# Second token group of a decoder layer: normalised in step 0, transposed in step 2

### What does this kernel compute?

```python
# attention on x: 16 heads of 64, with a norm of its own in front
x = ln(x + attn(ln_affine(x), Wq, Wk, Wv, Wo))
# cross attention: x is the memory's query side; 16 heads of 8, key bias b, length mask
x = ln(x + xattn(ctx, x, b, seq_len))
# 8 experts of 128 -> 256 -> 128, the best 2 of a softmax router, silu(g) * u
x = ln(x + moe(x, router_w, gate_w, up_w, down_w))
```

### Which lines change?

Group 1 is normalised at the end of step 0 and not of step 1, ahead of that step's reciprocal on VectorE. Its transposes, XTF and XTh come in step 2 and not 3, XTl in step 3 and not 4. The ring of banks deals "xt" of group 1 three places earlier.

```diff
-NORM_STEP = (None, 1, 7, 10)
-SETUP = {3: [("xt", 1)], 8: [("xt", 2)], 14: [("xt", 3)]}
+NORM_STEP = (None, 0, 7, 10)
+SETUP = {2: [("xt", 1)], 8: [("xt", 2)], 14: [("xt", 3)]}
```

### Where does the old version spend its time?

The page is one execution under the profiler, slowest core; times in us unless marked ns, Lnnn a source line. Parts: engine busy times, 40 slices in busy tenths (PEclk is TensorE's granted clock), DMA queues, the critical chain, the costliest instruction groups (busy, mean ns, idle before and its releaser), DMA issues.

```text
span 235.1 us, 6468 instructions
## 1 busy us (share of the span) xinstructions
PE 219.4 (93%) x2360; PEld 204.3 (87%) x2360; DVE 180.5 (77%) x474; ACT 134.6 (57%) x465; POOL 108.7 (46%) x159
## 2 busy tenths in 40 slices
PE   7788899999999898999889999999999999999991
PEld 7688799989999798889679998999999899999991
DVE  2488788888777996668984898967999548959865
ACT  3478667576674757873566324476535664444540
POOL 2466688666954385333562023532243312522431
PEclk9999999999999999999999999999999999999999
DMA  5996030438450015021033040330000000000010
GB/s 139 327 412 287 3 102 3 116 80 244 123 191 3 0 37 169 7 81 26 2 103 105 1 107 0 108 102 3 0 4 24 5 3 0 24 3 0 0 28 22
DMA packets 18040, 17.61 MB, mean 75 GB/s; under 512 B 3310, under 2 KB 16120, under 8 KB 17336
## 3 DMA queue, kind: packets, MB, share of 16 engines
q1 hardware_dynamic: 17144, 16.66, 23.3%
q10 hardware_dynamic: 864, 0.53, 0.9%
HBM read 11.69 MB, written 5.25 MB: 72 GB/s over the span
## 4 chain that ended last, share of the span: by engine, by line
PE 62%; DVE 19%; DMA 5%; issue 4%; ACT 4%; SPq 2%; POOL 1%; POOLq 0%; DVEq 0%; ACTq 0%
PE bank L1289 10%; PE bank L1044 7%; PE bank L1045 6%; PE bank L1046 6%; PE bank L1050 6%; PE bank L1094 5%; PE bank L1120 5%; PE bank L1133 4%; DVE NMX L854 3%; ACT EX L658 3%; PE bank L1189 3%; DVE NMX L832 2%; PE bank L1263 2%; PE bank L1075 2%; PE bank L1177 2%
## 5 line engine op out<-in xcount | busy, mean ns | idle before, releaser
L658 ACT ACTIVATE EX<-bank,NMX 128x128 f32<-128x128 f32 x128 | 46.0, 372 | 34.6 <-DVE NMX L854 34.5
L523 POOL TENSOR_TENSOR EX<-EX,RCP 128x512 f32<-128x512 f32 x32 | 33.3, 1042 | 27.3 <-DVE RCP L961 27.0
L636 ACT ACTIVATE SG<-bank 128x512 f32<-128x512 f32 x32 | 19.1, 598 | 33.5 <-PE bank L1046 33.5
L1289 PE MATMUL bank<-WD,HT 128*128 128x128 f32 x256 | 34.7, 278 | 0.3 <-DVE HT L908 0.3
L880 DVE SCALAR_TENSOR_TENSOR SG<-SG,bank 128x512 f32<-128x512 f32 x32 | 21.9, 683 | 14.6 <-ACT SG L636 14.5
L1289 PEld LDWEIGHTS bank<-WD,HT 128*128 128x128 f32 x256 | 31.2, 192 | 1.0 <-issue 0.9
L534 POOL TENSOR_TENSOR Z<-WY,Z 128x256 f32<-128x256 f32 x26 | 19.0, 729 | 27.8 <-ACT WY L651 27.8
L915 DVE COPY PTs<-bank 128x512 f32<-128x512 f32 x32 | 22.0, 687 | 9.9 <-PE bank L1050 9.8
L658 ACT ACTIVATION_READ_ACCUMULATOR EX<-bank,NMX 128x1 f32 x128 | 26.9, 210 | 0.0
L832 DVE TENSOR_REDUCE NMX<-bank 128x4 f32<-128x512 f32 x32 | 21.8, 682 | 2.1 <-PE bank L1177 1.9
L854 DVE TENSOR_REDUCE NMX<-bank 128x4 f32<-128x512 f32 x32 | 21.3, 665 | 1.3 <-PE bank L1094 1.3
(11 more groups left out here) (167 smaller groups left out, 591.4 us busy)
## 6 DMA issues: line engine op xcount, KB each, us to landing
k_rows<-KT SPq DMA_DIRECT2D x12, 192.0 KB, 3.4
KP<-k_rows SPq DMA_DIRECT2D x4, 576.0 KB
q_rows<-QT SPq DMA_DIRECT2D x12, 192.0 KB, 2.4
QP<-q_rows SPq DMA_DIRECT2D x8, 288.0 KB
RAWG<-in_L_ffn_gate_w SPq DMA_DIRECT2D x1, 1024.0 KB, 9.7
RAWU<-in_L_ffn_up_w SPq DMA_DIRECT2D x1, 1024.0 KB, 11.7
WD<-in_L_ffn_down_w SPq DMA_DIRECT2D x1, 1024.0 KB, 11.1
WV<-in_L_attn_Wv SPq DMA_DIRECT2D x1, 512.0 KB, 7.1
```

The source lines that it names most:

```text
L523: g.tensor_tensor(e, e, RCP[:, n % 4, :, None].broadcast_to([P, HU, P]), ALU.mult).then_inc(s["p_norm"], 1)
L658: ins = a.activation(EX[:, n % 3, j * P:(j + 1) * P], bank[S_BANK[n % 3]][:, j * P:(j + 1) * P], ACT.Exp, bias=NMX[:, n % 4, j:j + 1], acc ...
L1289: ins = mm(to[:, h2 * D:(h2 + 1) * D], HT[:, f % 2, i, h2 * P:(h2 + 1) * P], WD[:, e, i, :], start=i == 0, stop=i == 1)
```

### What were the times without the change?

| what | value |
|---|---|
| time, median of 3 | 236.83 us (236.5 to 236.87) |
| profiled execution | 236.88 us, span 235.1 us |
| PE busy | 219.4 us, 93% |
| DVE busy | 180.5 us, 77% |
| ACT busy | 134.6 us, 57% |
| POOL busy | 108.7 us, 46% |
| granted clock | 0.998 |

### What was expected?

Up to about 25 us a loop of maxima, exponentials and reciprocal bounds each step, then TensorE; 0.2 - 0.1 + 0.4 gives about 0.5 us, of which 0.4 on 236.83 makes 237.2 us, range 236.5 to 238.0.

### Faster or slower?

The kernel needs nearly the same time, 0.35% more.

| | before | after |
|---|---|---|
| median of 22 runs | 236.51 us | 237.22 us |
| lowest to highest | 236.31 to 236.87 | 236.84 to 239.37 |
| profiled execution, time / span | 236.88 / 235.1 us | 236.85 / 235.0 us |

The ratio after to before is 1.0035, with a 95% interval of 1.0024 to 1.0045: slower by 0.35%, some 0.8 us by the ratio and 0.71 us between the medians. The spread grew too, from 0.56 us to 2.53 us.

What follows compares the result with a forecast made beforehand.

Steps and rivals of the forecast that it cites:

- The sum: 0.2 - 0.1 + 0.4, about 0.5 us later at step 4's exponentials and step 5's scores; 0.4 us counted at the end.
- The gains are covered: Slow norm ran beside step 1's exponentials, gives under 0.1 us; XTl's 0.66 us wait hidden, scores need step 4's exponentials too.
- The norm ahead of the reciprocal: Step 0, VectorE: norm ends at 14.81 us, so the reciprocal (14.63) and next maxima come some 0.2 us later.
- the gain from the faster norm: Step 1, VectorE: norm of 2.25 us ended hardly later than ScalarE's exponentials, so it gives back under 0.1 us.
- XTh was put at 0.4 us: Step 2, ScalarE: XTh (0.47 us, some 0.4 net) ahead of step 3's first exponential, which had no idle time before it.
- a little may be absorbed later: After step 5's scores: of about 0.5 us delay a little is absorbed, leaving 0.4 us at the end.

Runs made afterwards that it cites:

- two sets: Whole change against the kernel before: 22 runs, median 237.22 us, ratio 1.0035; again beside the late-RS runs, 12 runs, 237.26 us, ratio 1.0033.

### Why was the prediction right, and what it left out?

The forecast was 237.2 us, slower by 0.4 us, in a range of 236.5 to 238.0; measured were 237.22 us against 236.51. The sum was laid upon 236.83 us, the median of the first three runs, which is 0.32 us above the median of 22. Part of the good agreement in microseconds is therefore luck: the forecast was +0.17%, the measurement +0.35% (0.24 to 0.45).

**The main cause.** The changed kernel is slower because its change puts work on the loop that bounds the first five steps (maxima on VectorE, exponentials on ScalarE, reciprocal, next maxima) and takes away only time that stood beside it. The norm of the second token group now stands ahead of step 0's reciprocal: with this part alone the scores of step 5 came 0.15 us later, and the fastest run was 0.18 us above the fastest of before. XTh, ScalarE's copy of that group, now stands ahead of step 3's exponentials: with XTh and XTl (the low part, taken by VectorE) put back to their old places and all else changed, those scores came at +0.14 us, with the whole change at +0.47 us (0.05 us of it the start's). From there TensorE works almost without a gap and the delay reaches the end. So of the 0.42 us some 0.15 is the norm's and some 0.3 XTh's. With an unused copy put on ScalarE at that place of the kernel before, which moved the work behind it by 0.46 us, the time rose by 0.47 us (ratio 1.0020).

**The gains are covered, as forecast.** The norm fell from 2.25 to 0.60 us, and TensorE's wait of 0.66 us for XTl went. The first turned into 2.06 us of idle time of VectorE, the second into a wait of 1.19 us for step 4's exponentials. With the norm moved alone, the 0.66 us wait stayed and those scores stood at 25.37 us, 0.22 us earlier than with everything moved (25.59).

**The sizes.** The norm ahead of the reciprocal was put at 0.2 us and moved it by 0.15 us; the gain from the faster norm was put at up to 0.1 us and was some 0.03 us (maxima of step 1 at +0.20, reciprocal of step 1 at +0.17). XTh was put at 0.4 us and measured 0.31 us, since it overlaps its neighbours by 0.11 us. The sum of 0.5 us at the scores of step 5 measured 0.42 to 0.47 us.

**The step that failed** is the last of the sum: the forecast took 0.5 us of delay at the scores of step 5 and counted 0.4 us of it at the end, since "a little may be absorbed later". No absorption shows: the fastest runs of the changed kernel were 0.53 and 0.57 us above the fastest of before, in two sets, the medians 0.71 and 0.56 us. The profile pair seems to show absorption, since the change's delay shrinks from 0.46 to 0.16 us at 94 us. But there the execution of before had waited 0.95 us for its DMA. With RS alone made late in the kernel before, which left its schedule as it was, the profiled execution (236.46 us) waited 0.17 us, and against it the changed kernel's two profiled executions (236.85 and 236.94 us) are 0.45 and 0.50 us late at the scores of step 5, 0.40 and 0.46 us late at 95 us, and 0.39 and 0.48 us slower in all.

**What the forecast did not have** is the slack that the norm in step 1 had against a late RS, the reciprocal standard deviation that it multiplies by. RS comes from GpSimd behind the low parts of Wq and Wk, hence behind their transfers. Before, RS was done at 14.22 and read at 15.30 us; after, done at 14.28 and read at 14.31. With RS made 0.70 us later by one doubled instruction, the kernel before kept its time (ratio 1.0000, 0.9989 to 1.0011), and the changed kernel lost about 2.5 us (ratio 1.0105, six runs). In its profiled execution Wq was late as well, the late norm ran beside GpSimd (1.53 us in place of 0.60) and TensorE's granted clock fell to 0.56 in a stretch of 2.5 us; how the 2.5 us divide among these was not measured. In two of the eight traces of this study Wq's third piece came over 1 us late by itself. And of 57 runs with the norm in step 0 (change, norm alone, change with XTh put back) six lay above 238.5 us, of 95 with the norm in step 1 none.

So it is shown that the changed kernel is open to a late RS where the other is not, and that the weights come late in some executions. That those six runs are such executions is likely but not shown, as none of them was profiled. Their clocks point the same way. Five of them (239.09 to 239.53 us) have a mean granted clock of 0.986 to 0.992 and the sixth (238.58 us) 0.998; of the six runs with RS made late, those from 239.12 us up have 0.986 to 0.993 and those at 238.59 and 238.84 us 0.998 and 1.000. No run of the kernels with the norm in step 1 whose clock is on record has less than 0.993. How much of the median is theirs stays open: the first set has 0.18 us between the shift of the fastest and that of the median, the second has none. With the norm in step 0 and XTh put back, no run of 11 was above 237.4, which at one run in ten may be chance.

### What carries over to other kernels?

Before moving work to an earlier step, find the loop that bounds that step and ask of each moved piece whether its new place lies on the loop and its old place in a gap: a long busy time in the old place or a wait that vanishes is worth nothing where the loop did not run through it. Look also at how long the operand has been ready at the new place; zero slack against something that comes from DMA costs nothing in a good execution and can cost microseconds in one where the transfer is late. And compare two traces stretch by stretch, since two single spans can agree while the medians differ.

### What did the hardware show?

- Two norms of 128x128 took 2.25 us beside GpSimd and 0.60 us alone. In the kernel before, each of the two ended 0.08 us behind a GpSimd instruction: the first (15.30 to 16.55 us) behind WVl, which ended at 16.47, the second (16.47 to 17.55) behind the next multiplication, which ended at 17.47. By the Trainium skill, SBUF — State Buffer, section "SBUF: two separate sides", the port pair that VectorE and GpSimd share is an exclusive lock held for a whole instruction, so the loser blocks; the trace agrees, with one GpSimd instruction waited out by each norm. The timeline of before, GpSimd and VectorE, in windows that part the two norms:

```profile
15.19 1.28 POOL L470 TENSOR_TENSOR WVl<-WV,WVh 128x512 fp32r<-128x512 f32 x1 [0.96 <-ACT WVh L595]
15.30 1.25 DVE L746 TENSOR_SCALAR XHAT<-X,BMV,RS 128x128 f32<-128x128 f32 x1
16.43 1.04 POOL L523 TENSOR_TENSOR EX<-EX,RCP 128x512 f32<-128x512 f32 x1
16.47 1.08 DVE L746 TENSOR_SCALAR XHAT<-X,BMV,RS 128x128 f32<-128x128 f32 x1
```

- Small ones wait as well: the variance of 128x2 took 0.17 us in the kernel before and 0.94 us (13.40 to 14.34) with the unused copy, where GpSimd's Wk part, late by its weights, ran until 14.31. XTl (128x256, both inputs in SBUF) took 0.41 us in step 4 of the kernel before and 0.76 us in step 3 of the changed one (20.79 to 21.55), where a GpSimd multiplication ran until 21.27; GpSimd's WVl, which began at 21.22 beside it, took 1.47 us in place of 1.28.
- In the changed kernel with a late RS, TensorE's granted clock was 1.00 from 20 to 22 us, 0.70 from 22 to 24 and 0.56 from 24 to 26.5, behind idle times of 1.22 and 1.92 us with some 3 us of work between them; 0.56 is near the lower of its two levels (1.2 of 2.4 GHz). The 256-column products took 0.41 us there and 0.28 elsewhere, and the delay grew from 2.38 us at step 3's scores to 3.23 us at step 5's. In the changed kernel at full clock it grew by 0.29 us there (0.18 to 0.47), so an estimate for the lower clock is the other 0.56 us. Idle times of 1.08 and 1.19 us in the changed kernel left the clock at 1.00.
